# Starting the expert blocks of a mixture-of-experts layer from a first table over 29 of 32 sequences

**Profile.** The page is one execution under the profiler, slowest core; times in us unless marked ns, Lnnn a source line. Parts: engine busy times, 40 slices in busy tenths (PEclk is TensorE's granted clock), DMA queues, the critical chain, the costliest instruction groups (busy, mean ns, idle before and its releaser), DMA issues.

```text
span 1381.0 us, 34864 instructions
## 1 busy us (share of the span) xinstructions
PE 1280.2 (93%) x10854; PEld 1122.6 (81%) x10854; DVE 1160.4 (84%) x5638; ACT 1034.0 (75%) x3396; POOL 442.3 (32%) x777
## 2 busy tenths in 40 slices
PE   5999999999999999999999999999983999999950
PEld 5888888888888888888888888888872999999940
DVE  6888888888888888888888888888874888888858
ACT  5888888888888888888888888888861555555527
POOL 1023322222222333222222223332223455555546
PEclk9999999999999999999999999999996999999985
DMA  2000000000000000000000000000213666666647
GB/s 79 2 5 19 18 15 14 13 14 13 14 13 13 14 19 17 16 13 14 13 14 13 14 13 14 13 22 17 84 61 97 201 208 213 216 209 209 214 148 281
DMA packets 67639, 89.72 MB, mean 65 GB/s; under 512 B 10352, under 2 KB 37107, under 8 KB 67456
## 3 DMA queue, kind: packets, MB, share of 16 engines
q1 hardware_dynamic: 57808, 70.28, 15.6%
q0 software_dynamic: 8640, 17.13, 3.6%
q10 hardware_dynamic: 1008, 0.08, 0.1%
HBM read 61.66 MB, written 26.71 MB: 64 GB/s over the span
## 4 chain that ended last, share of the span: by engine, by line
PE 56%; DVE 22%; ACT 17%; issue 2%; DMA 1%; POOL 0%; SPq 0%; POOLq 0%; ACTq 0%; DVEq 0%
PE ps_s L1073 9%; PE ps_f L877 8%; ACT probs L509 8%; PE ps_a L877 7%; PE ps_b L911 7%; PE ps_s L899 6%; PE ps_s L918 6%; ACT probs L511 6%; PE ps_b L1082 5%; PE ps_a L1082 4%; DVE pt L753 4%; DVE probs L625 3%; DVE probs L626 3%; PE ps_s L902 2%; DVE probs L611 2%
## 5 line engine op out<-in xcount | busy, mean ns | idle before, releaser
L509 ACT ACTIVATE probs<-probs,neg_max 128x256 f32<-128x256 f32 x512 | 255.6, 499 | 142.5 <-DVE neg_max L615 142.5
L611 DVE CUSTOM_DVE_ANT_0 probs<-ps_s,mask 128x256 f32<-128x256 f32 x512 | 214.7, 419 | 18.6 <-PE ps_s L902 15.1
L416 POOL TENSOR_SCALAR ln_b<-mv 128x2 f32<-128x2 f32 x32 | 6.1, 189 | 698.2 <-DVE mv L676 698.2
L918 PE MATMUL ps_s<-ident,probs 128*128 128x128 f32 x1536 | 204.7, 274 | 0.0
L571 ACT ACTIVATE m_tanh<-ps_s 128x256 f32<-128x256 f32 x284 | 108.8, 383 | 124.1 <-PE ps_s L1073 113.9
L511 ACT ACTIVATE probs<-probs,neg_max 128x128 f32<-128x128 f32 x512 | 198.9, 389 | 0.0
L911 PE MATMUL ps_b<-pt,f_y 128*64 128x256 f32 (+1 forms) x2048 | 194.7, 332 | 2.2 <-issue 1.1
L625 DVE TENSOR_SCALAR probs<-probs,inv_sums 128x256 f32<-128x256 f32 x512 | 180.6, 353 | 9.1
L475 POOL DMA_INDIRECT y_tok<-m_y,m_dest x142 | 139.6, 983 | 143.0 <-DVE m_dest L803 117.1
L899 PE MATMUL ps_s<-qk 64*128 64x256 f32 x1024 | 173.3, 412 | 10.2 <-DVE pt L753 5.0
L918 PEld LDWEIGHTS ps_s<-ident,probs 128*128 128x128 f32 x1536 | 173.4, 142 | 0.3 <-issue 0.2
(11 more groups left out here) (155 smaller groups left out, 2950.5 us busy)
## 6 DMA issues: line engine op xcount, KB each, us to landing
m_w<-in_w SPq DMA_DIRECT2D x142, 256.0 KB
m_x<-queue SPq DMA_DIRECT2D x71, 133.0 KB, 2.8
f_y<-y_tok SPq DMA_DIRECT2D x32, 256.0 KB, 6.4
queue<-empty SPq DMA_DIRECT2D x8, 532.0 KB
x_raw<-in_x SPq DMA_DIRECT2D x32, 128.0 KB, 2.1
out_x<-f_y SPq DMA_DIRECT2D x16, 256.0 KB, 4.4
y_tok<-m_y,m_dest POOLq DMA_INDIRECT x142
queue<-z,slot_now POOLq DMA_INDIRECT x128, 2.4
```

Source lines behind the costliest of these rows:

```text
L509: act.activation(row[:, 0:2 * P], row[:, 0:2 * P], ACT.Exp, scale=-1.0, bias=neg_max[:, pair, h, 0:1], accum_out=sums[:, d % 2, pair, h, 0:1])
L611: dve.tensor_tensor_reduce(out=row[:, 0:2 * P], in0=ps_s[:, pair, h, 0:2 * P], in1=mask[:].rearrange("p a b -> p (a b)"), scale=-1.0, scal ...
L918: ins = pe.transpose(ps_s[:, pair, h, dst:dst + P], probs[:, buf, pair, h, src:src + P], ident[:])
```

**Starting point.**

| | us |
|---|---|
| median of three runs | 1383.94 |
| the profiled execution, its own time | 1382.81 |
| its span | 1381.0 |
| TensorE busy (share) | 1280.2 (93%) |
| VectorE busy (share) | 1160.4 (84%) |
| ScalarE busy (share) | 1034.0 (75%) |
| GpSimd busy (share) | 442.3 (32%) |

**Task.**

```python
# x: 32 sequences x 256 tokens x 128; 16 heads of 64; 8 experts, hidden 512, 2 chosen per token
q, k, v = (einsum('bse,hed->bhsd', x, W) + b for W, b in ...)
attn = softmax(where(causal, q @ k.T / sqrt(64), -inf))
x = layernorm(x + (attn @ v).reshape(B, S, 1024) @ Wo + bo)
xn = (x - mean) * rsqrt(var + eps) * gamma + beta
w, idx = top_k(softmax(xn @ router_w.T / 1.5), 2)
y = sum over the two chosen experts of w * (silu(xn @ W1[e]) @ W2[e])
out = layernorm(x + y)
```

**Patch.** The loop over the sequences ends with the last attention step. The first 51 blocks are those that are full when 29 sequences are counted; their table is made in the last attention step, in four parts. What the two extra steps did for the last two sequences is put between the first eight expert blocks, on all engines, with other places in PSUM. A second table, for the other 20 blocks, is made in six parts behind blocks 10 to 15, and SyncE waits for it and for all tokens ahead of fetching block 51. The number of blocks and the work of each stay as they are. The drain of the attention on TensorE now has block 0's transpose in it.

```diff
+    COUNTED = SEQS - 3
+    NJ1 = -(-(TOP * COUNTED * S - E * (ROWS - 1)) // ROWS)
...
-            for n in range(SEQS + 2):
+            for n in range(SEQS):
...
-        MID = range(1, SEQS + 1)
-        LATE = range(2, SEQS + 2)
+        MID = range(1, SEQS)
+        LATE = range(2, SEQS)
@@ sync
-            sp.wait_ge(table_done, 1)
...
+            sp.wait_ge(first_table_done, 1)
             load_weights(0)
+            for par in range(2):
+                sp.wait_ge(tokens_sent[par], (COUNTED + 1 - par) // 2 * TILES * TOP * 16)
+            load_rows(0)
             load_weights(1)
-            sp.wait_ge(spare_zeroed, 16)
-            for par in range(2):
-                sp.wait_ge(tokens_sent[par], SEQS // 2 * TILES * TOP * 16)
-            load_rows(0)
             load_rows(1)
             for j in range(NJ):
+                if j + 2 == NJ1:
+                    sp.wait_ge(table_done, 1)
+                    sp.wait_ge(spare_zeroed, 16)
+                    for par in range(2):
+                        sp.wait_ge(tokens_sent[par], SEQS // 2 * TILES * TOP * 16)
@@ gpsimd
             sequences(step)
+            norm(SEQS)
+            send_tokens(SEQS)
             for j in range(NJ):
+                if j == 8:
+                    send_tokens(SEQS + 1)
@@ scalar
+            copy_outputs(LAST)
+            first_pt(LAST)
             affine(0)
+            copy_outputs(LAST + 1)
+            router_exponentials(SEQS)
             for j in range(NJ):
...
+                if j == 2:
+                    act.wait_ge(zt_ready, SEQS)
+                    act.activation(xnt[:], ps_f[:, 0:S], ACT.Identity, scale=gamma_sb[:, 0:1],
+                                   bias=beta_sb[:, 0:1]).then_inc(xnt_done, 1)
+                if j == 4:
+                    router_exponentials(SEQS + 1)
@@ vector
+            def first_table(part):
+                if part == 0:
+                    link(dve.tensor_tensor(t_used[:], ..., ALU.is_ge))
+                    link(dve.tensor_reduce(t_steps[:], t_used[:], AX.X, ALU.add))
+                    cumulate(t_steps[:])
+                if part == 1:
+                    link(dve.tensor_scalar(t_jump[:], t_steps[:], -float(ROWS), float(CAP), ALU.mult, ALU.add))
+                    find_experts(0, NJ1)
+                if part == 2:
+                    find_offsets(0, NJ1)
+                    link(dve.scalar_tensor_tensor(out=t_row[:, 0:NJ1], ...))
+                if part == 3:
+                    dve.tensor_scalar(tab_w[:, 0:NJ1], ...)
+                    dve.tensor_scalar(tab_x[:, 0:NJ1], ...).then_inc(first_table_done, 1)
...
             def step(n, q, d):
...
+                if n == SEQS - 1 and q == 3:
+                    first_table(3)
                 if d < LAST:
                     dve.wait_ge(scores_ready, d * 2 + 1)
...
+                if d >= 1:
+                    second_pt(d)
+                if n == SEQS - 1 and q < 3:
+                    first_table(q)
...
+            second_pt(LAST)
+            router_difference(SEQS)
             for j in range(NJ):
...
                 keep(j)
+                if j == 0:
+                    for i in range(TILES):
+                        residual(SEQS, i)
+                    variance(SEQS, 2)
+                    variance(SEQS, 3)
+                    router(SEQS, 1)
+                if j == 1:
+                    places(SEQS)
+                    slots(SEQS, 3)
+                if j == 3:
+                    router_difference(SEQS + 1)
+                if j == 5:
+                    router(SEQS + 1, 1)
+                if j == 6:
+                    places(SEQS + 1)
+                if j == 7:
+                    slots(SEQS + 1, 3)
+                if 10 <= j < 16:
+                    second_table(j - 10)
@@ tensor
+            step_outputs(LAST)
             transpose_x(0)
+            pe.wait_ge(max_done, LAST * 4)
+            pe.wait_ge(probs_done, LAST * 2 - 1)
+            transpose_probs((LAST - 1) % 2, 0).then_inc(pt_first_ready, 1)
+            pe.wait_ge(xnt_done, SEQS - 1)
+            router_logits(SEQS)
+            pe.wait_ge(probs_done, LAST * 2)
+            transpose_probs((LAST - 1) % 2, 1).then_inc(pt_second_ready, 1)
+            step_outputs(LAST + 1)
             for j in range(NJ):
                 hidden(j)
+                if j == 0:
+                    pe.wait_ge(ot_done, LAST)
+                    for i in range(TILES):
+                        output_projection(SEQS, i)
                 if j + 1 < NJ:
                     transpose_x(j + 1)
+                if j == 1:
...
+                    ranks(SEQS)
+                if j == 2:
...
+                        ins = pe.transpose(ps_f[:, i * P:(i + 1) * P], z[:, (SEQS - 1) % 2, i, 0:D], ident[:])
+                    ins.then_inc(zt_ready, 1)
+                if j == 3:
+                    pe.wait_ge(xnt_done, SEQS)
+                    router_logits(SEQS + 1)
+                if j == 6:
+                    pe.wait_ge(r_diff_done, SEQS)
+                    pe.wait_ge(chosen_any_done, SEQS)
+                    ranks(SEQS + 1)
                 if j >= 1:
                     output(j - 1)
```

More of the change, by code:

```diff
@@ L147, in postln_block @@
         t_cum = sb("t_cum", [P, E])
-        t_past = sb("t_past", [P, NJ, E])
+        t_limit = sb("t_limit", [P, E + 1])
+        t_taken = sb("t_taken", [P, E + 1])
+        t_left = sb("t_left", [P, E])
+        t_skip = sb("t_skip", [P, E])
+        t_jump = sb("t_jump", [P, E])
+        t_past = sb("t_past", [P, NJ1, E])
         t_expert = sb("t_expert", [P, NJ])
[L150 to L153, removed]
+        t_part = sb("t_part", [P, NJ1, E])
+        t_offset = sb("t_offset", [P, NJ])
+        t_line = sb("t_line", [P, NJ])
         t_row = sb("t_row", [P, NJ])
-        t_col = sb("t_col", [P, NJ])
         tab_x = sb("tab_x", [1, NJ], I32)
@@ L249, in postln_block @@
         tail_done = sem("tail_done")
+        first_table_done = sem("first_table_done")
         table_done = sem("table_done")
@@ L283, in expert_out, with logits_at, ranks_at, projection_at @@
             return (ps_b if j % 2 == 0 else ps_a[:, 1])[:, i * P:(i + 1) * P]
+        def logits_at(n):
+            if n < SEQS:
+                return ps_s[:, 1, 0, 384:384 + TILES * E]
+            return ps_a[:, 1, 0:TILES * E] if n == SEQS else ps_f[:, 256:256 + TILES * E]
+        def ranks_at(n):
+            return ps_s[:, 1, 0, 384:384 + (TILES + 1) * E] if n < SEQS else ps_f[:, 384:384 + (TILES + 1) * E]
+        def projection_at(n, i):
+            return ps_f[:, 0:D] if n < SEQS else ps_f[:, i * D:(i + 1) * D]
         def sequences(step):
-            for n in range(SEQS + 2):
+            for n in range(SEQS):
                 for q in range(QUADS):
                     step(n, q, n * QUADS + q)
-        MID = range(1, SEQS + 1)
-        LATE = range(2, SEQS + 2)
+        MID = range(1, SEQS)
+        LATE = range(2, SEQS)
         @block.sync
@@ L340, in load_rows @@
                              ).then_inc(m_x_loaded[buf], 16)
+            sp.wait_ge(first_table_done, 1)
             load_weights(0)
+            for par in range(2):
+                sp.wait_ge(tokens_sent[par], (COUNTED + 1 - par) // 2 * TILES * TOP * 16)
+            load_rows(0)
             load_weights(1)
-            sp.wait_ge(spare_zeroed, 16)
-            for par in range(2):
-                sp.wait_ge(tokens_sent[par], SEQS // 2 * TILES * TOP * 16)
-            load_rows(0)
             load_rows(1)
             for j in range(NJ):
+                if j + 2 == NJ1:
[3 more added lines that the diff above has]
+                        sp.wait_ge(tokens_sent[par], SEQS // 2 * TILES * TOP * 16)
                 if j + 2 < NJ:
                     load_rows(j + 2)
-                if j + 2 < NJ:
                     load_weights(j + 2)
@@ L384, in _ @@
             pool.memset(neg_two[:], -2.0)
+            pool.memset(t_limit[:], 0.0)
+            pool.memset(t_taken[:], 0.0)
             pool.iota(expert_no[:], [[1, E]], base=0, channel_multiplier=0,
@@ L520, in _, with router_exponentials, copy_outputs, first_pt @@
             evacuate_qk(0, 1)
+            def router_exponentials(n):
+                act.wait_ge(r_diff_done, n - 1)
+                act.activation(r_exp[:], r_diff[:], ACT.Exp, scale=1.0 / ROUTER_TEMP).then_inc(r_exp_done, 1)
+            def copy_outputs(d):
+                par, first = (d - 2) // QUADS % 2, (d - 2) % QUADS * 2
+                act.wait_ge(o_ready, d - 1)
+                act.activation(ot[:, par, first:first + 2, :].rearrange("p c t -> p (c t)"), ps_b[:], ACT.Copy
+                               ).then_inc(ot_done, 1)
+            def first_pt(d):
+                act.wait_ge(pt_first_ready, d)
+                act.activation(pt[:, 0], ps_s[:, 0, :, 0:3 * P], ACT.Copy).then_inc(pt_first_done, 1)
             def step(n, q, d):
                 if q == 1 and n in LATE:
```

(154 more changed lines are left out.)

**Estimate beforehand.** Between attention and expert stages the kernel before was taken as bound by one serial chain, not an engine. Saving 27.5 - 3 - 1.6 - 3.5 = 19.4 us gave 1364.5 us, between 1358 and 1370; faster by over 0.2% 0.96.

**Effect.** New time over old: 0.984, so faster.

The changed kernel took 1363.82 us, the median of eight runs (1361.19 to 1365.05), beside 1385.56 us for the kernel before in eight runs (1383.64 to 1388.52): a ratio of 0.984, 95% interval 0.9828 to 0.9852. That is 21.7 us less. The profiled execution's span went from 1381.0 to 1359.5 us.

The account below looks back on a forecast made before the run.

Parts of the forecast that it names:

- main term: Join of attention and expert stages, last attention products to block 1: 13.0 us in place of 40.5, so 27.5 saved.
- four terms: 27.5 us saved at the join; lost: 3 to the first table, 1.6 to TensorE work between blocks, 3.5 to VectorE work.
- I put 3 us on the path: Last attention step: the first table, about 4.7 us of work on already busy VectorE, lengthens the path by 3 us.
- 3.5 us lost: Blocks 1 to 15: routing and second table add 10 us of VectorE work, 8 us is free, 3.5 us lost.
- TensorE's own added ranks, transposes and logits: Between the expert blocks: these moved pieces cost TensorE an estimated 1.6 us.
- The end: The stage behind the expert blocks: claimed to be as before, with no change in time.
- The feared disturbance of all 71 blocks: Expert blocks: VectorE and store queue out of step, 0.45 us lost per block, 32 us, 1396 us; slower given 0.02.

**Why the prediction was right, and which terms were off.**

The measured time is 1363.82 us for a forecast of 1364.5, and faster as forecast. The mechanism was right, and its main term to 0.4 us. That the time came within 0.7 us is in part luck: the saving was 21.7 us where 19.4 were forecast, and the median of the kernel before rose from 1383.94 to 1385.56 us with five more runs. Two of the four terms were off, in opposite directions.

**The main cause, as forecast: block 1 no longer waits for a serial chain.** From the last attention products but one to the hidden products of block 1 the kernel before took 40.52 us and the changed one 12.64, a saving of 27.88 us; forecast were 13.0 us left and 27.5 saved. An experiment divides the saving. With the early table and fetch kept, but the last two sequences routed ahead of the blocks as before, the stretch took 26.02 us and the kernel 1375.59 us. So 14.50 us came from making the table and fetching block 0 under the last attention step, and a further 13.38 us from putting projection, norm and routing of the last two sequences between the blocks. How the first part divides between table and fetch is open, and the second part was not tried without the first. A part of the second is the clock: in that experiment TensorE falls to the lower clock while it waits for the routing (0.67 mean granted clock from 1050 to 1060 us), and block 0's hidden products take 3.62 us; in the changed kernel they take 1.93. The Trainium skill says in "TensorE: Matmul & The Clock Gate" (Part 1: The HAM clock gate) that activity holds TensorE at 2.4 GHz and that idle, it drops to 1.2. This case agrees: 0.50 in the ten microseconds of the kernel before without a matmul, and 1.00 once the hole is filled, in the profiled execution. Where the clock dipped at the join all the same (two experiments that leave it as it is), the stretch took 14.25 and 14.76 us in place of 12.64, so the saving itself differs by some 2 us between executions.

**The first table cost more than forecast: the term "I put 3 us on the path".** It is 4.48 us of VectorE work, and the last attention step, that of the last sequence, grew by 3.73 us, from 31.50 to 35.23, while the forecast had 3 us for 4.7. The forecast counted too much of the step's idle time on VectorE (15 in 100) as usable: 1.7 us, where 0.75 were hidden. The step grew in each of the three quads of heads that hold a part of the table (by 1.01, 1.24 and 1.48 us) and not in the one that holds none. With the table made twice the kernel took 1368.52 us, 4.7 us more for another 4.3 us of work; in its trace the one quad of the three without a dip of TensorE's clock grew by 1.44 us for 1.43 us of work, so nothing was left to hide it in. In neither of two places did the table cost less: with it moved behind the operations for which TensorE was seen to wait, those waits (1.3 and 1.4 us) vanished, the step took 34.99 us and the kernel 1364.62 us. The step runs in a loop, copy, maxima, exponentials, normalisation, copy, and the table lengthens that loop in either place. The start of the last attention products but one moved by 4.55 us in all; 0.66 of it was there before the table began, and 0.36 of that already at a copy of `pt` that started at 977.20 us in place of 976.84, ahead of any changed work.

The Trainium skill puts a fixed term of about 150 cycles on a VectorE operation at 0.96 GHz ("VectorE: DVE Perf Modes", The TRN2 errata — SBUF-src ops pay a fixed extra latency per instruction), and gives (N + 151) / 0.96 ns for a float32 add. The comparison that finds the experts took 0.75 us on 568 elements before and takes 0.58 on 408, which is that formula to the hundredth, so cutting the table from 71 to 51 blocks saves little.

**The work between the blocks cost less: the term "3.5 us lost" measured zero.** From block 1 to the last output products the blocks took 261.24 us before and 262.33 after, and TensorE waited for nothing in them. The 1.09 us are TensorE's own added ranks, transposes and logits, forecast at 1.6 us: the four blocks with them are 0.2 to 0.45 us longer. The forecast had about 0.5 us of VectorE free in each block, and let the larger pieces stall TensorE. The longest piece of the second table is 1.15 us, over twice that, and none of the six (4.7 us together) made TensorE wait; what did not fit into its block must have been worked off in later ones, which the buffers between the engines allow. That is inferred: no run changed the buffers or put the table in as one piece. In the kernel with the early table and without routing between the blocks, the second table cost nothing measurable (261.24 us again). The reserve is small: with the second table made twice the blocks took 3.78 us longer, and TensorE waited 3.1 us for VectorE.

**The end**, forecast as unchanged, was 0.74 us longer; most of it is the last fetch of the results (5.05 us in place of 4.39 on the chain). No run was made on that.

The sum of the two profiles is -27.88 + 4.55 + 1.09 + 0.74 = -21.50 us, for a forecast of -27.5 + 3 + 1.6 + 3.5 = -19.4: it had the delay up to the last attention products 1.55 us and the end 0.74 us too low, the work between the blocks 4.0 us too high, and the saving at the join 0.4 us too low. The feared disturbance of all 71 blocks did not occur: from 1200 to 1300 us both kernels have TensorE busy all the time and VectorE busy 85.32 us.

**What to carry to other kernels.**

Look for a serial chain between two stages that are each bound by an engine, and ask what the first unit of the second stage truly needs; here full blocks could be named from 29 of 32 sequences, and that, with the routing of the last two moved between the blocks, took 27.9 us off a 40.5 us join. Work taken off such a chain should go where the bound engine is another one: 4.5 us of VectorE work cost 3.7 us in a stage whose loop runs through VectorE, and 4.7 us, cut into six pieces, cost nothing in a stage bound by TensorE with 0.5 us a block free; twice as much there cost 3.8 us. A wait seen in the trace is worth its time only if nothing behind it ends at the same moment; moving two waits of 1.3 and 1.4 us away gave back nothing.

**What the runs showed of the hardware that was not expected.**

The clock granted to TensorE dipped in the last attention step or right behind it in three of the five profiled executions that had the early table. It stood at 1.00 in that of the changed kernel; with the table moved behind it was 0.61 from 1030 to 1035 us, where the attention products of that moment took 2.83 us in place of 1.52; with the second table made twice, which changes nothing there, 0.81 in the same stretch; with the first table made twice 0.70 from 1010 to 1015 and 0.66 from 1030 to 1035 us. Ahead of these last two TensorE had been busy for 2.28 of 5 us (1005 to 1010) and 1.10 of 5 us (1025 to 1030); in the changed kernel it was busy for 2.52 of 5 us from 1025 to 1030, and the clock stayed at 1.00.

The dips belong to the execution and not only to the edit: the same three executions also show one from 30 to 35 us (0.66, 0.70 and 0.66, against 1.00 in the other three), in a step that all these kernels have in common, and there two copies of `pt` lie 8.3 to 8.9 us apart in place of 7.3. So a dip costs 1 to 2 us in these traces, and medians of four executions that differ by a microsecond or two say little about an edit. How much of the spread of the measured times comes from such dips is not shown, since one execution of each kernel has a trace.
